# Splitting the key loop of a recurrent attention stage into a ScalarE loop and a VectorE loop

## What was changed

The one loop over the 8 chunks becomes two. The first issues the key matmuls and both exponentials of all chunks and keeps their events in two lists; the second issues the scan and the addition of all chunks. The arithmetic, the buffers and the order on each single engine stay the same; what differs is the state of the `Region` objects at the moment when each instruction's waits are collected.

```diff
+            ek_evs = [None] * NCH
+            eku_evs = [None] * NCH
             for p in range(NCH):
                 bk, dk = banks.acquire(pin=True)
                 ek_ev = proj_group(lambda j: bp(XK0, j), NCH, bk, dk,
...
                               deps=[ek_ev] + R_ek.wr_deps())
                 banks.read(bk, e_ek)
                 R_ek.did_write(e_ek)
+                ek_evs[p] = e_ek
                 e_eku = bld.op("act", lambda q, p=p, bk=bk, l=l: q.activation(
                     bp(XB0, p), banks.t[bk][:, 0:ts], AF.Exp,
...
                 R_bp["xb"].did_write(e_eku)
+                eku_evs[p] = e_eku
+            for p in range(NCH):
                 lam_b = lam[:, l, p:p + 1].broadcast_to([128, ts])
                 e_sd = bld.op("dve", lambda q, p=p, lam_b=lam_b:
                               q.tensor_tensor_scan(
                                   sdf[:, p, 1:ts + 1], lam_b,
                                   ekf[:, p, :], sdf[:, p, 0:1],
                                   ALU.mult, ALU.add),
-                              deps=[e_ek, e_cj] + ev_lam_all
+                              deps=[ek_evs[p], e_cj] + ev_lam_all
                               + R_sd.rd_deps())
...
                 e_den = bld.op("dve", lambda q, p=p: q.tensor_tensor(
                     sdf[:, p, 0:ts], sdf[:, p, 0:ts],
                     bp(XB0, p), ALU.add),
-                    deps=[e_sd, e_eku] + R_bp["xb"].rd_deps()
+                    deps=[e_sd, eku_evs[p]] + R_bp["xb"].rd_deps()
                     + R_state.rd_deps())
```

## What the kernel has to compute

```python
h = layernorm(x, ln1_w[l], ln1_b[l]); hh = time_shift(h)
xk = h * tmk[l] + hh * (1 - tmk[l])        # likewise xv, xr
k = xk @ Wk[l].T ; v = xv @ Wv[l].T ; sr = sigmoid(xr @ Wr[l].T)
lam = exp(-exp(time_decay))                # per channel
# state over time t:  sd[t+1] = lam*sd[t] + exp(k[t])
#                     sn[t+1] = lam*sn[t] + exp(k[t])*v[t]
den = sd[t] + exp(k[t] + time_first)
num = sn[t] + exp(k[t] + time_first)*v[t]
x = x + (sr * num / den) @ Wo[l].T
# then a channel mix: x = x + sigmoid(xr2 @ Wcr.T) * (relu(xk2 @ Wck.T)**2 @ Wcv.T)
```

## The kernel as it stood

| | |
|---|---|
| time, two runs | 6276.06 and 6478.33 us (median 6377.19) |
| profiled execution, its time | 6271.29 us |
| profiled execution, span of its slowest core (core 4) | 6269.7 us |
| TensorE matmul busy | 4098.0 us (65%) |
| VectorE busy | 2808.2 us (45%) |
| ScalarE busy | 2069.5 us (33%) |
| GpSimd busy | 968.1 us (15%) |
| chain that ended last, by engine | PE 34%, DMA 26%, DVE 18%, issue 8%, POOL 7%, ACT 7% |

### Profiler output for the unedited kernel

One profiled execution on the slowest core, in us unless ns is written; L12 is line 12 of the kernel. 1 busy time (PEld: TensorE's weight loads), 2 busy tenths in 40 slices (PEclk: granted clock), 3 DMA queues, 4 the chain that ended last, 5 costly groups with the idle time before them and its releaser, 6 DMA issues.

```text
span 6269.7 us, 64206 instructions; the slowest of 8 cores (6255.7 to 6269.7 us)
## 1 busy us (share of the span) xinstructions
PE 4098.0 (65%) x18700; PEld 1908.6 (30%) x18700; DVE 2808.2 (45%) x4164; ACT 2069.5 (33%) x3003; POOL 968.1 (15%) x1332
## 2 busy tenths in 40 slices
PE   2346458677594866758576685866858769577455
PEld 0012123233242433324233242432424324233222
DVE  3463154353535435353453435435354353542544
ACT  3333033423233342323334233342333424333121
POOL 2322322322223222232321000000000000000000
PEclk6577679788797978879798897988979889798777
DMA  5355557566565756657574341423414224143233
GB/s 174 119 162 184 177 166 228 182 214 196 182 227 164 236 190 209 202 183 234 170 230 135 101 134 59 144 88 101 135 60 141 93 96 138 61 137 126 84 127 103
DMA packets 410481, 954.71 MB, mean 152 GB/s; under 512 B 31936, under 2 KB 42384, under 8 KB 410144
## 3 DMA queue, kind: packets, MB, share of 16 engines
q1 hardware_dynamic: 299344, 576.98, 28.5%
q0 software_dynamic: 100400, 355.26, 17.6%
q10 hardware_dynamic: 10400, 18.35, 0.8%
HBM read 825.95 MB, written 124.52 MB: 152 GB/s over the span
## 4 chain that ended last, share of the span: by engine, by line
PE 34%; DMA 26%; DVE 18%; issue 8%; POOL 7%; ACT 7%; DVEq 0%; POOLq 0%; ACTq 0%; SPq 0%
PE bank L417 29%; DMA wstage<-wsrc 23%; POOL wconv L329 5%; DVE bpool L609 3%; PE bank L463 3%; DMA wring<-wcache 2%; DVE sdf L659 2%; POOL wcache L333 2%; DVE snf L706 2%; ACT bpool L447 2%; DVE snf L537 2%; ACT h L576 1%; DVE sdf L668 1%; DVE rwkv L749 1%; DVE snf L532 1%
## 5 line engine op out<-in xcount | busy, mean ns | idle before, releaser
L417 PE MATMUL bank<-bpool,wring 128*128 128x448 bf16 x12480 | 2611.0, 370 | 1240.4 <-DVE bpool L609 648.2
L417 PEld LDWEIGHTS bank<-bpool,wring 128*128 128x128 bf16 x12480 | 1242.0, 101 | 2629.2 <-issue 1631.0
L329 POOL CAST wconv<-wstage 128x1024 bf16<-128x1024 f32 x440 | 492.8, 1120 | 2134.5 <-DMA wstage<-wsrc 2134.5
L609 DVE SCALAR_TENSOR_TENSOR bpool<-dsq,cvb,h 128x448 bf16<-128x448 bf16 x880 | 631.9, 722 | 89.7 <-DVE bpool L609 4.1
L848 DVE TENSOR_TENSOR sdf<-rwkv,bank 128x448 f32<-128x448 bf16 x160 | 99.3, 621 | 847.6 <-PE bank L417 847.6
L417 PE MATMUL bank<-rwkv,wring 128*128 128x448 bf16 x1280 | 289.3, 395 | 255.4 <-DVE rwkv L749 255.4
L990 POOL DMA_DIRECT2D out<-xres x5 | 4.3, 852 | 2899.1 <-issue 2546.2
L463 PE MATMUL bank<-bpool,ones 128*1 128x448 bf16 x440 | 172.6, 572 | 424.3 <-ACT bpool L447 424.3
L585 DVE COPY bcol<-h 128x8 bf16<-128x8 bf16 x45 | 9.6, 213 | 910.2 <-ACT h L576 909.7
L645 ACT ACT_TABLE_LOAD x19 | 24.4, 1283 | 1125.7 <-PE bank L417 1125.7
L447 ACT ACTIVATE bpool<-xres 128x3584 bf16<-128x3584 f32 x55 | 175.0, 3182 | 561.8 <-DVE xres L764 328.9
(11 more groups left out here) (79 smaller groups left out, 4155.5 us busy)
## 6 DMA issues: line engine op xcount, KB each, us to landing
wring<-wcache SPq DMA_DIRECT2D x1100, 512.0 KB, 4.3
wstage<-wsrc POOLq DMA_DIRECT2D x440, 512.0 KB, 4.9
wcache<-wconv POOLq DMA_DIRECT2D x440, 256.0 KB, 2.5
xres<-x ACTq DMA_DIRECT2D x5, 1792.0 KB, 28.2
snf<-x ACTq DMA_DIRECT2D x5, 1792.0 KB, 9.5
out<-xres POOLq DMA_DIRECT2D x5, 1792.0 KB, 6.8
cvs<-cvec SPq DMA_DIRECT2D x1, 192.0 KB, 2.5
```

The source lines that it names most:

```text
L329: ev_cvt = bld.op("gps", lambda q, s=s: q.tensor_copy(wconv[:, s, :], wstage[:, s, :]), deps=cdeps)
L417: last = q.matmul(banks.t[bank][:, 0:w], ap, moving_fn(j), start=(j == 0), stop=(j == nacc - 1))
L609: q.scalar_tensor_tensor(bp(base, c), dsq[:, c, :], cvb[:, row, c:c + 1], h[:, c, 0:ts], ALU.mult, ALU.add),
```

## Forecast, written ahead of the run

The prediction took VectorE to set the key phase's pace, with an added wait of 4.3 us in 14 of 20 passes: 60 us, a little more with late weights, on 6276 us gives 6340 us, range 6305 to 6385 us.

## Measured

Change in run time: +1.2%.

The changed kernel took 6432.34 us as the median of 13 runs (6339.47 to 6819.6), the kernel before 6452.59 us of 12 (6268.19 to 6702.01). The ratio is 1.0122 with a 95% interval of 1.0061 to 1.0183, so the change made the kernel about 1.2% slower, on 6276 us some 6353 us; the mean spans in the third row say 1.1%.

The account below looks back on a forecast made before the run.

Parts of the forecast that it names:

- What the stage is bound by: Key phase: VectorE sets the pace, 14.4 us from first to eighth addition; freeing ScalarE's exponentials buys next to nothing.
- The size per pass: Key phase: the first addition waits for chunk 7's exponential, near 4803 us, so it and the eighth come 4.3 us later.
- The count of passes: Attention passes: weight conversion up to 2126 us absorbs the delays of six passes; 14 of 20 count.
- The sum: Whole kernel: 14 x 4.3 = 60 us, a little more with late weights; 6276 us becomes 6340 us.
- The prediction's other outcome: Key phase: freed exponentials shorten the pairs, or other waits swallow the shift; time stays at about 6270 us.

## Review

### Why the prediction was right in its mechanism and wrong in its count

**The main cause is one wait.** In the changed kernel VectorE's first addition of each attention pass waits for ScalarE's last exponential, because the `xb` buffer of all eight chunks is tracked as one region and the second loop is built after all eight writes are on record. It stood 78.1 us idle there in 20 passes. With each addition waiting for its own chunk's exponential alone, and the two loops kept, the mean span of a die fell from 6327.3 to 6250.4 us, where the kernel before had 6260.1 us, so this wait is the whole loss and a little more.

**What the stage is bound by: right.** The prediction said that VectorE sets the pace of the key phase and that ScalarE's freed exponentials buy next to nothing. With the long wait gone and the exponentials free, the kernel took 6250.4 us per die against 6260.1 us before: 9.7 us, or 0.15%, is all that the intended part of the change brings. Part of it is read directly, since the stretch from the first scan to the end of the eighth addition shrank by 16.02 - 15.79 = 0.23 us a pass from tile 2.1 on; the rest was not taken apart. The Trainium skill says ("Perfetto Trace Analysis", Optimization Strategy) that the most contended engine can change between stretches of one kernel. The trace agrees: over the whole changed kernel TensorE was busiest (65% of the span, VectorE 44%), and in the 14 us behind the wait (4847 to 4861 us) it was VectorE, with 12.54 us against TensorE's 10.32 us.

**The size per pass: nearly right.** The prediction put the shift at 4.3 us, from TensorE's 0.19 us per matmul and two exponentials behind the last keys. As a mean of the eight cores the first addition starts later by 3.84 us (tiles 0.1 to 1.0), 3.87 us (1.1 to 2.0) and 4.05 us (2.1 to 3.4), and the eighth ends later by 3.48, 3.47 and 3.82 us. The difference between the two is the slight shortening of the seven pairs behind it, which the prediction took as costing what they did.

**The count of passes: wrong, and this is the step that failed.** The prediction let only 14 of 20 passes count, since the chain of waits led through the conversion of weights up to 2126 us and the delays of the first six would "go into waiting that is there already". There was no such waiting after the first tile (tile 0.0; tile 1.0 is the first of layer 1), and 19 passes counted. The trace of the kernel before shows the conversion's instructions in four stretches (stretch, its length, GpSimd's busy time and count, granted clock, DMA share, GB/s):

```profile
0.00:741.00 741.00, 114.68 (x104) 0.68 0.51 159
741.00:1551.00 810.00, 118.06 (x104) 0.82 0.62 198
1551.00:2120.00 569.00, 79.48 (x71) 0.85 0.62 202
2120.00:2371.00 251.00, 37.57 (x33) 0.84 0.63 199
```

A layer needs 104 groups. Layer 0's were converted at 741 us, within tile 0.0, whose 397 us show that it did wait for them. Layer 1's were converted by 1551 us, and tile 1.0, the first to use them, ran from 1871.6 to 2140.9 us. The 71 groups converted between 1551 and 2120 us belong to layer 2. So the ring load at 2120 us, which the chain puts down to a conversion and to its store in the cache,

```profile
2114.24 5.37 DMA wcache<-wconv
```

read groups that had long been there. What SyncE, which issues these loads, waited for in the kernel before says the same (what held it, us in total, times, the longest; first in tile 0.0, 379.1 to 767 us, then from 767 us to the end):

```profile
SPq L148 <- PE bank L417: 215.6, 37, 48.5
SPq L148 <- DMA wcache<-wconv: 142.9, 23, 8.3
...
SPq L148 <- PE bank L417: 4948.4, 890, 55.7
```

After tile 0.0 no wait for a store is left; in tile 1.0 SyncE waited for TensorE alone, 238.5 us in 44 waits. Tile 1.0's length says the same: 271.7 us, where tiles 0.1 to 0.4 took 1089.7/4 = 272.4 us each. Why the chain went to the store all the same is read from the code and was not tried: the program counts all stores from one buffer on one semaphore, so that a wait whose count was reached long before can be put down to the latest increase. The chip settles what the passes cost: with the long wait in the first six passes alone the mean span of a die was 6266.1 us, 15.7 us more than without it.

**The sum.** 14 x 4.3 = 60 us came close to the truth by luck, because two errors offset each other: too few passes, and a little too much for each. 19 passes with the eighth addition's shifts above make 5 x 3.48 + 5 x 3.47 + 9 x 3.82 = 69 us (in tile 0.0 it moved by 0.07 us), and the mean span of the profiled cores grew by 67.8 us. The ratio on 6276 us gives 6353 us, within the range of 6305 to 6385 us. The median over all 13 runs, 6432.34 us, lies above that range; the kernel before has a median of 6452.59 us, so what lifts both is not this change. The prediction's other outcome, that other waits swallow the shift, would have needed VectorE not to set the end of the stage, and it does: the reciprocals start after the eighth addition, and the products wait for the reciprocals.

**What stays open.** Tile 0.0, with the wait in it, was 5.1 us shorter than before, and each tile from 2.1 on lost some 0.8 us behind the attention stage besides its wait (196.30 against 195.49 us from the output projection to the next first scan; 195.49 us on die 0 with each addition waiting for its own exponential alone). Neither was taken apart.

### What to carry to other kernels

When a loop is split in two under coarse dependency tracking, look at what the tracker remembers at the moment when each instruction's waits are collected: the same "latest write to this buffer" that named this chunk inside one loop names the last chunk after the split. Price such a wait by where the waiting instruction stands in its engine's order: on the first addition it cost 3.9 us a pass, and the same wait from the fifth on cost nothing (6251.1 us per die, against 6250.4 us without that wait). And before a chain of waits is used to write delays off, check when the named producer was done, what the engine that issues the transfer itself waited for, and whether the stage said to be held up takes longer than its neighbours.

### What the runs showed that had not been expected

While weights are converted in the background the same tile takes longer: 1086.3/4 = 271.6 us for tiles 1.1 to 1.4 of the kernel before, 1042.2/4 = 260.6 us for tiles 2.1 to 2.4. VectorE's key stage takes part in it, without any wait on weights in it: the stretch from the first addition to the end of the eighth averaged 15.92 us in tiles 1.1 to 2.0 and 14.76 us from 2.1 on. The trace of the kernel before shows where this happens. On core 4, 140 of the 160 scans and 140 of the 160 additions overlap no conversion instruction of GpSimd, and take 1149 to 1154 ns and 624 to 629 ns. Of the 20 of each that overlap one, 8 scans take longer, 1706 to 2001 ns, and 13 additions, 1204 to 1428 ns; the conversions grow as well, as in tile 1.1 (L329 is the conversion):

```profile
1318.95 1.27 POOL L329 CAST wconv<-wstage 128x1024 bf16<-128x1024 f32 x1 [6.96 <-DMA wstage<-wsrc]
...
1319.46 1.71 DVE L659 TENSOR_TENSOR_SCAN sdf<-lam,sdf,ekf 128x448 f32<-128x448 f32 x1
...
1328.39 1.66 POOL L329 CAST wconv<-wstage 128x1024 bf16<-128x1024 f32 x1 [6.56 <-DMA wstage<-wsrc]
...
1329.33 1.21 DVE L668 TENSOR_TENSOR sdf<-sdf,bpool 128x448 f32<-128x448 f32 x1
```

Over all its instructions that overlap a conversion, this core's VectorE took some 7.6 us more per tile in tiles 1.1 to 1.4 than at the instructions' medians, and ScalarE nothing. How much of the 11 us per tile that explains was not tried.
